# Graph network kernel: the gather space cleared by ScalarE, in-degree matmuls between the histogram's, degree roots stored during it, row codes loaded first

## The edit

- The clearing of `early` (in 14 parts) and of eleven small tiles moves from GpSimd memsets to ScalarE activations with scale 0.
- The splitting of the two bias rows moves from VectorE, after the histogram, to GpSimd, ahead of the gathers. SyncE stores and reloads them at once.
- The 98 in-degree matmuls of each half no longer stand in a block. Two or three follow each of the first 38 histogram matmuls of a half, and a half begins at the 1st and at the 41st histogram matmul.
- The reciprocal of the in-degrees, their transposes, the root and its three parts stand between histogram steps 80 and 98 and not behind step 98. Six of the twelve stores of the roots are issued by ScalarE, six by SyncE.
- SyncE loads the row codes of the first groups and x of the first group ahead of the stores of the roots.
- `count_i` and `low_i` move to other tiles.

```diff
+        CLEANS = 14
+        TURN, LAST = 40, 80
 def fast_sync(sp):
+            sp.wait_ge(padded, 11)
+            sp.wait_ge(bias_parts, 1)
+            (6 stores to bias_tab, wait, 8 loads of bdiag)
             sp.wait_ge(rows_set, 1)
             sp.dma_start(srow_tab, srows16[0:G, :, :]...).then_inc(rows_saved, 16)
...
                 if s == 0:
-                    (6 stores to bias_tab)
-                    sp.wait_ge(root_parts, 1)
-                    (12 stores to root_tab)
                     sp.wait_ge(rows_saved, 16)
-                    (8 loads of bdiag)
-                    sp.wait_ge(root_saved, 16 * 12)
...
                         load(g, fx, (x, hs_tab, x1_tab)[s], ph.x_in)
...
+                            if s == 0 and isinstance(g.g, int) and g.g == 0:
+                                sp.wait_ge(root_parts, 1)
+                                for k in range(3):
+                                    roots_out(sp, k, (2, 3))
+                                sp.wait_ge(root_saved, 16 * 12)
                             sp.dma_start(fq[g.r][0:9 * B, :], root_tab...).then_inc(ph.q_in[g.r], 16)
 def fast_pool(pool):
-            nc.gpsimd.memset(early_flat, 0.0).then_inc(f_clean, 1)
-            (11 memsets of small tiles)
-            pool.wait_ge(f_clean, 1)
+            pool.wait_ge(loaded, 16 * LOADS)
+            for l, row in enumerate((b1b, b2b)):
+                step(nc.gpsimd.tensor_copy(bparts[:, l, 0, :], row[0:1, :]))
+                step(nc.gpsimd.tensor_tensor(vres[:, 0, :], row[0:1, :], bparts[:, l, 0, :], ALU.subtract))
+                step(nc.gpsimd.tensor_copy(bparts[:, l, 1, :], vres[:, 0, :]))
+                step(nc.gpsimd.tensor_tensor(vres[:, 1, :], vres[:, 0, :], bparts[:, l, 1, :], ALU.subtract))
+                step(nc.gpsimd.tensor_copy(bparts[:, l, 2, :], vres[:, 1, :]))
+            pool.sem_inc(bias_parts, 1)
+            pool.wait_ge(f_clean, CLEANS)
             pool.wait_ge(slots_set, 1)
 def fast_vector(dve, n):
             places(0)
-            for t in range(24):
+            for t in range(TURN):
                 hots(t, t % 4)
             dve.wait_ge(f_in, 1)
             places(1)
-            for t in range(24, NC):
+            for t in range(TURN, LAST):
                 hots(t, t % 4)
             dve.wait_ge(f_in, 2)
             step(nc.vector.tensor_scalar(deg_in, pD[0][:, 0:G * B], 1.0, None, ALU.add))
             nc.vector.reciprocal(ndst[:, :], deg_in).then_inc(f_recip, 1)
+            for t in range(LAST, LAST + 6):
+                hots(t, t % 4)
+            dve.wait_ge(f_degt, 1)
+            (copy to degT16)
+            for t in range(LAST + 6, LAST + 10):
+                hots(t, t % 4)
+            dve.wait_ge(root_set, 1)
+            (five operations that make rparts)
+            for t in range(LAST + 10, NC):
+                hots(t, t % 4)
             dve.wait_ge(f_hist, NC)
...
-            (copy to degT16; ten operations that make bparts; five that make rparts)
             dve.wait_ge(f_norm, 2)
 def fast_scalar(act):
+            width = early_flat.shape[1] // CLEANS
+            for k in range(CLEANS):
+                nc.scalar.activation(early_flat[:, k * width:(k + 1) * width]..., ones[:, :]...to_broadcast(...), ACT.Copy, scale=0.0).then_inc(f_clean, 1)
+            (the same for fd, fq, bdiag, vdeg, vedge)
             act.wait_ge(f_recip, 1)
             nc.scalar.activation(ndst[:, :], ndst[:, :], ACT.Sqrt).then_inc(f_norm, 1)
+            act.wait_ge(f_degt, 1)
+            act.wait_ge(f_deg16, 1)
+            nc.scalar.activation(rootT, pB[0]..., ACT.Sqrt).then_inc(root_set, 1)
+            act.wait_ge(root_parts, 1)
+            for k in range(3):
+                roots_out(act, k, (0, 1))
 def fast_tensor(pe):
-            degrees_in(0)
-            for t in range(24):
-                hist(t, t % 4, start=t == 0)
-            degrees_in(1)
-            for t in range(24, NC):
-                hist(t, t % 4, stop=t == NC - 1)
-            (wait for f_recip, four transposes)
+            for t in range(NC):
+                hist(t, t % 4, start=t == 0, stop=t == NC - 1)
+                h, k = divmod(t, TURN)
+                if h < 2 and k < TURN - 2:
+                    if k == 0:
+                        pe.wait_ge(f_hp, h + 1)
+                    last = degrees_in(h, G * k // (TURN - 2), G * (k + 1) // (TURN - 2))
+                    if k == TURN - 3:
+                        last.then_inc(f_in, 1)
+                if t == LAST + 2:
+                    (wait for f_recip, four transposes)
```

More of the change, by code:

```diff
@@ L286, in gnn @@
         row_codes = [t[:, :, :].rearrange("p h g -> p (h g)").bitcast(BF16)[:, 0:2 * SLOTS].rearrange("p (h n) -> p h n", h=2) for t in (kT, t0, t1, t2)]
-        count_i = code_space[0][:, 0:G * B].bitcast(I32)
-        low_i = code_space[1][:, 0:G * B].bitcast(I32)
+        count_i = flat(xT[0])[:, 0:G * B].bitcast(I32)
+        low_i = flat(xT[1])[:, 0:G * B].bitcast(I32)
         count_low, count_high = hotc[0][:, 0, :], hotc[0][:, 1, :]
@@ L307, in gnn @@
         ranked = own("ranked"); rank_off = own("rank_off"); ends_set = own("ends_set"); starts_summed = own("starts_summed")
-        rows_placed = own("rows_placed"); packed_dense = own("packed_dense"); dense_set = own("dense_set"); dense_turned = own("dense_turned"); starts_set = own("starts_set"); starts_turned = own("starts_turned")
+        rows_placed = own("rows_placed"); packed_dense = own("packed_dense"); dense_set = own("dense_set"); dense_turned = own("dense_turned"); starts_turned = own("starts_turned")
         picks_set = own("picks_set"); tiles_picked = own("tiles_picked"); checked = own("checked"); check_sum = own("check_sum")
@@ L314, in gnn @@
         f_clean = own("f_clean"); padded = own("padded"); root_set = own("root_set"); root_parts = own("root_parts"); root_saved = own("root_saved")
-        bias_parts = own("bias_parts"); bias_saved = own("bias_saved"); bias_in = own("bias_in"); both_set = own("both_set"); rows_set = own("rows_set"); rows_saved = own("rows_saved"); counts_split = own("counts_split");
+        bias_parts = own("bias_parts"); bias_saved = own("bias_saved"); bias_in = own("bias_in"); both_set = own("both_set"); rows_set = own("rows_set"); rows_saved = own("rows_saved"); counts_split = own("counts_split"); bias_step = own("bias_step")
         class Phase:
@@ L726, in slow_tensor, with roots_out @@
                 groups(pe, mm)
-        def fast_sync(sp):
+        def roots_out(eng, k, chunks):
+            for c in chunks:
+                m = min(P, G * B - c * P)
+                eng.dma_start(root_tab[c * P:c * P + m, 3 * k:3 * k + 3, :],
+                              rparts[k][0:m, c, :].rearrange("c (o p) -> c o p", o=1).to_broadcast([m, 3, P])).then_inc(root_saved, 16)
+        def fast_sync(sp):
+            sp.wait_ge(padded, 11)
+            sp.wait_ge(bias_parts, 1)
+            for l in range(2):
+                for k in range(3):
+                    sp.dma_start(bias_tab[l:l + 1, 3 * k:3 * k + 3, :], bparts[:, l, :, :]).then_inc(bias_saved, 16)
+            sp.wait_ge(bias_saved, 16 * 6)
+            for l in range(2):
+                for i in range(B):
+                    sp.dma_start(bdiag[9 * i:9 * i + 9, l, i * D:(i + 1) * D], bias_tab[l]).then_inc(bias_in, 16)
             sp.wait_ge(rows_set, 1)
@@ L735, in fast_sync @@
                 if s == 0:
[L736 to L740, removed]
-                    sp.wait_ge(root_parts, 1)
[L742 to L746, removed]
-                    sp.wait_ge(rows_saved, 16)
[L748 to L751, removed]
-                    sp.wait_ge(root_saved, 16 * 12)
+                    sp.wait_ge(rows_saved, 16)
                 if s == 1:
@@ L825, in fast_pool, with step @@
         def fast_pool(pool):
-            nc.gpsimd.memset(early_flat, 0.0).then_inc(f_clean, 1)
[L828 to L834, removed]
-            pool.wait_ge(f_clean, 1)
+            pool.wait_ge(loaded, 16 * LOADS)
+            done = 0
+            def step(ins):
+                nonlocal done
+                done += 1
+                ins.then_inc(bias_step, 1)
+                pool.wait_ge(bias_step, done)
+            for l, row in enumerate((b1b, b2b)):
[6 more added lines that the diff above has]
+            pool.wait_ge(f_clean, CLEANS)
             pool.wait_ge(slots_set, 1)
@@ L1009, in fast_vector @@
             nc.vector.reciprocal(ndst[:, :], deg_in).then_inc(f_recip, 1)
+            for t in range(LAST, LAST + 6):
+                hots(t, t % 4)
+            dve.wait_ge(f_degt, 1)
+            nc.vector.tensor_copy(degT16[:, :, :], pB[0][:, :].rearrange("p (c q) -> p c q", c=4)).then_inc(f_deg16, 1)
+            for t in range(LAST + 6, LAST + 10):
+                hots(t, t % 4)
+            dve.wait_ge(root_set, 1)
+            step(nc.vector.tensor_copy(rparts[0], rootT))
+            step(nc.vector.tensor_tensor(rootT, rootT, rparts[0], ALU.subtract))
```

(48 more changed lines are left out.)

## What the kernel has to compute

```python
def _graphconv(h, src_idx, dst_idx, W, b, n_nodes):
    deg_out = segment_sum(ones, src_idx);  deg_in = segment_sum(ones, dst_idx)
    norm_src = rsqrt(maximum(deg_out, 1)); norm_dst = rsqrt(maximum(deg_in, 1))
    msgs = (h * norm_src[:, None])[src_idx]
    agg = segment_sum(msgs, dst_idx)
    return agg * norm_dst[:, None] @ W + b

h = relu(_graphconv(x, src, dst, W1, b1)); h = relu(_graphconv(h, src, dst, W2, b2))
x = _layernorm(x + h)
edge_new = relu(concat([x[src], x[dst]]) @ We1 + be1) @ We2 + be2
agg = segment_sum(edge_new, dst)
mesh_new = relu(concat([x, agg]) @ Wn1 + bn1) @ Wn2 + bn2
return _layernorm(x + (x + mesh_new))
```

## Where the time went without the edit

| | |
|---|---|
| median of 3 runs | 1478.43 us |
| the profiled execution: its own time, span of the trace | 1477.16 us, 1475.4 us |
| TensorE busy, VectorE busy | 1240.7 us (84%), 1202.7 us (82%) |
| ScalarE busy, GpSimd busy | 954.2 us (65%), 874.4 us (59%) |
| busy from 0 to 90 us: TensorE, VectorE, ScalarE | 8.83, 75.76, 1.28 us |
| busy from 90 to 160 us: TensorE, VectorE, ScalarE | 46.07, 60.67, 0.00 us |
| busy from 160 to 187 us: TensorE, VectorE, ScalarE | 1.88, 14.09, 1.66 us |
| busy from 300 to 500 us (stage 0): TensorE, VectorE | 198.43, 169.10 us |
| ScalarE copy of 128x512 f32, mean of one | 585 ns |
| first gather of stage 0 on GpSimd | at 92.98 us |

### One profiled run, no edit

How to read it: one execution, slowest core, us unless ns; L and a number is a source line. 1 busy time by engine, 2 the same in 40 slices (tenths; PEclk the granted TensorE clock), 3 DMA queues, 4 the chain that set the end, 5 groups by cost and what they waited for, 6 DMA issues and landing times.

```text
span 1475.4 us, 36460 instructions
## 1 busy us (share of the span) xinstructions
PE 1240.7 (84%) x7786; PEld 934.6 (63%) x7786; DVE 1202.7 (82%) x4569; ACT 954.2 (65%) x2650; POOL 874.4 (59%) x825
## 2 busy tenths in 40 slices
PE   1036389999999787877877499999999999999997
PEld 0022067877877676666666367777777777777774
DVE  7988778888888589999999658777778877777776
ACT  0000057777777577777777557777777777777776
POOL 5248777777000177776777277766666666666660
PEclk9997699999999899999999889999999999999999
DMA  1000257777666578888888513333333333333331
GB/s 35 0 9 22 52 167 212 212 216 210 191 193 187 173 237 265 265 263 263 266 262 262 193 54 110 109 108 105 103 102 106 105 108 107 108 108 107 107 105 71
DMA packets 154744, 216.87 MB, mean 147 GB/s; under 512 B 45230, under 2 KB 60240, under 8 KB 154696
## 3 DMA queue, kind: packets, MB, share of 16 engines
q1 hardware_dynamic: 129608, 190.52, 41.4%
q0 software_dynamic: 25088, 25.85, 7.3%
HBM read 163.80 MB, written 78.04 MB: 164 GB/s over the span
## 4 chain that ended last, share of the span: by engine, by line
PE 67%; DVE 20%; issue 5%; ACT 4%; DMA 2%; SPq 1%; DVEq 0%; ACTq 0%; POOL 0%; POOLq 0%
PE pA L1374 8%; PE pD L1454 6%; PE pB L1421 6%; PE pC L1460 6%; PE pC L1462 6%; PE pB L1416 5%; PE pA L1388 5%; PE pC L1374 4%; PE pB L1427 3%; PE pB L1426 3%; DVE fst L1130 3%; PE pA L1396 3%; PE pA L1397 3%; DVE early L1122 2%; DVE fhot L1113 2%
## 5 line engine op out<-in xcount | busy, mean ns | idle before, releaser
L853 POOL DMA_INDIRECT early<-in_x_dram,sidx x196 | 216.1, 1102 | 107.1 <-issue 95.3
L853 POOL DMA_INDIRECT ga<-hs_tab,sidx x100 | 114.9, 1149 | 184.4 <-DMA hs_tab<-go 138.6
L1416 PEld LDWEIGHTS pB<-w,aT 128*128 128x128 f32 x1568 | 205.9, 192 | 23.3
L1416 PE MATMUL pB<-w,aT 128*128 128x128 f32 x1568 | 206.6, 275 | 0.0
L1236 ACT COPY aT<-pA 128x512 f32<-128x512 f32 x196 | 114.7, 585 | 89.2 <-PE pA L1374 85.1
L853 POOL DMA_INDIRECT ga<-x_tab,sidx x100 | 101.3, 1013 | 92.8 <-issue 70.6
L1190 DVE TENSOR_TENSOR aT<-pC,early 128x512 f32<-128x512 f32 x98 | 67.8, 692 | 87.8 <-PE pC L1374 87.8
L853 POOL DMA_INDIRECT late<-hs_tab,sidx x96 | 111.4, 1160 | 40.6 <-issue 40.6
L853 POOL DMA_INDIRECT late<-x_tab,sidx x96 | 96.8, 1009 | 61.8 <-issue 61.5
L1224 ACT ACTIVATE go<-early,fnm,frs 128x128 f32<-128x128 f32 x300 | 125.7, 486 | 1.9 <-DVE fnm L1106 1.9
L853 POOL DMA_INDIRECT ga<-x_tab,didx x100 | 104.9, 1049 | 30.5 <-issue 30.5
(11 more groups left out here) (284 smaller groups left out, 3532.0 us busy)
## 6 DMA issues: line engine op xcount, KB each, us to landing
early<-in_x_dram SPq DMA_DIRECT2D x97, 256.0 KB
hs_tab<-go SPq DMA_DIRECT2D x50, 256.0 KB
gx<-hs_tab SPq DMA_DIRECT2D x50, 256.0 KB
x_tab<-go SPq DMA_DIRECT2D x50, 256.0 KB, 2.9
gx<-x_tab SPq DMA_DIRECT2D x50, 256.0 KB
gx<-in_x_dram SPq DMA_DIRECT2D x49, 256.0 KB
out_dram<-go SPq DMA_DIRECT2D x49, 256.0 KB, 2.5
late<-in_x_dram SPq DMA_DIRECT2D x48, 256.0 KB
```

What stands on the lines that cost most here:

```text
L853: nc.gpsimd.indirect_dma_start(out=dest, out_offset=None, in_=(x, hs_tab, x1_tab)[s][:, :], in_offset=bass.IndirectOffsetOnAxis(ap=index, ...
L1416: last = nc.tensor.matmul(pB[g.b][:, i * P:(i + 1) * P], aT[g.b][:, i * P:(i + 1) * P], (w1 if s == 0 else w2)[:, :], start=False, stop=i ...
```

## A guess before measuring

VectorE was taken to bound the preamble and TensorE an unchanged stage 0. Savings of 20.7, 8.7 and 14.3 us sum to 43.7 us; less 2 us, 1478.4 - 41.7 gives about 1437 us, range 1428 to 1450 us.

## Measured

Change in run time: -1.8%.

The changed kernel takes 1452.20 us (median of 4 runs, 1451.41 to 1452.84) against 1478.62 us before in the same comparison: a ratio of 0.982, with a 95% interval of 0.9808 to 0.9832. It is faster by 26.4 us; 41.7 us were forecast, and the time lies above the range of 1428 to 1450 us. The span of the trace fell from 1475.4 to 1450.3 us.

The account below looks back on a forecast made before the run.

Parts of the forecast that it names:

- its three terms: VectorE's preamble path: clear to ScalarE 20.7 us, in-degree matmuls spread 8.7 us, bias split and row-code wait gone 14.3 us.
- Moving the clear from GpSimd to ScalarE: Preamble: VectorE's two-element operation falls from 20.93 to some 0.2 us, so 20.7 us go; first gather moves to about 72 us.
- The end of the preamble: Before stage 0: bias split (2.9 us) and wait for row codes queued behind stores (11.42 us) leave VectorE, 14.3 us.
- The step that failed: Histogram: in-degree matmuls spread between steps remove VectorE's idle 4.35 and 4.34 us during their blocks, 8.7 us.
- a part of 2 us: Preamble allowance against the gain: GpSimd's ten bias operations may delay VectorE, and histogram steps with in-degree matmuls may lengthen.
- The clock: Histogram: steps that carry in-degree matmuls may be a little longer while the clock is low, within the 2 us allowance.
- The rival of the forecast: Stage 0: earlier gathers overlap its loads; a dozen more 4.3 us row-code waits cost 52 us, 1487 us; slower: 0.03.

## Review

### Why the prediction was wrong: two of its three terms held

**Main cause of the measured gain.** Moving the clear from GpSimd to ScalarE is worth 20.6 us of the 26.4 us: with the memset alone put back on GpSimd the changed kernel took 1472.75 us instead of 1452.20 us. While GpSimd cleared 25088 columns (21.01 us), a VectorE operation on two elements took 20.93 us, and with the clear on ScalarE it takes 0.22 us. The forecast had 20.7 us for this. The Trainium skill, "SBUF — State Buffer", section "SBUF: two separate sides", says that GpSimd and a VectorE operation in a two-port mode share a pair of ports, which the one that starts first holds for its whole instruction while the other is blocked, and that ScalarE is outside this. The traces agree, with 20.93 us beside 21.01 us, and no such row beside ScalarE's 22.32 us; whether the operation on two elements runs in such a mode, no row shows.

**The end of the preamble** was right as well. The forecast said that 2.9 us of bias work and an 11.42 us wait for row codes leave VectorE's path, 14.3 us. Between the last histogram step and stage 0 VectorE needed 185.74 - 162.26 = 23.5 us before and needs 159.83 - 154.14 = 5.7 us after. Of the 17.8 us, some 3.4 us are the root parts and a copy, which only moved ahead into the histogram: 14.4 us are left. This part was read from the two traces and not undone by itself, but a difference of runs bears it out: with the in-degree matmuls in two blocks, the changed kernel took 34.6 us less than the kernel before (1443.22 against 1477.85 us), and less the 20.6 us of the clear that is 14.0 us.

**The step that failed** is the one that spread the in-degree matmuls: "spread out they fit between histogram steps: 8.7 us", with longer steps priced at a part of 2 us. Spreading removed two VectorE waits of 4.35 us, as said, and made the 76 histogram steps that carry in-degree matmuls 0.67 us long instead of 0.44 us, which is 76 x 0.23 = 17.5 us. Instead of 8.7 us won, about 9 us were lost: with the matmuls in two blocks again and all else as changed, the kernel took 1443.22 us instead of 1452.20 us, 9.0 us less. With 20.7 + 14.4 - 9 = 26.1 us the account closes.

That they fit had been judged without a price for going from one kind of matmul to the other. In a block 98 in-degree matmuls take 5.39 us (0.055 us each); between histogram matmuls, at the low clock of this stretch, each visit costs some 0.2 us more, because the in-degree matmuls have weights of 64 columns and the histogram's have 128. In the changed kernel the 64-column weights start to load only 0.44 us after the histogram matmul has started, with TensorE's weight loader idle for 0.34 us behind no wait that the profile shows; with 128-column weights the load starts 0.01 us after it, and the in-degree matmuls 0.30 us after it. Some time is lost on the way back too: two in-degree matmuls hold up the next histogram matmul for 0.20 us, and not 0.11 us. Two more runs show that it is the visit and the width. With seven chunks of 14 in each half instead of 38 small ones, so 62 visits fewer, the kernel took 1439.32 us: 0.21 us for each visit saved. With the same matmuls in the same 76 places, but with weights of 128 columns, it took 1430.05 us, 22.2 us less, and VectorE waited for nothing in the histogram. Some 3.4 us of the 22.2 (76 x 0.045) are not TensorE's: VectorE's own step was 0.39 us there and not 0.44 us, for a reason that stays open. So the idea of the step was sound and its form was not; that kernel is 47.7 us faster than the kernel before (ratio 0.9677), which is more than the 41.7 us that were forecast. The Trainium skill, "TensorEngine Tiling (Array Packing)", section "Key Properties", says that a change of the tiling mode drains TensorE. It gives no figure, and the profile names no mode; if 64-column weights between 128-column ones are such a change, the runs here agree, and put about 0.2 us on one visit and return.

**The clock** was named in the forecast as worth a part of 2 us, and it is a part of the loss. In the changed kernel a histogram matmul lasts 0.51 us through all the mixed steps, where the kernel before reached 0.34 us after the block and some dense histogram matmuls. With dense filler matmuls ahead of each half the steps began at 2.4 GHz with 0.34 us and 0.43 to 0.46 us a step, and went over into a stretch with a granted clock of 0.50, in which a matmul took 0.51 us and a step 0.67 us again; the kernel took 1446.95 us. So at 2.4 GHz the mixed steps would have been near VectorE's 0.44 us; but in this mixed work the clock fell, and a warm start did not last. Nor is the low clock enough by itself: in the run with 128-column weights the first 15 histogram matmuls took 0.49 to 0.51 us, and 13 steps of that stretch were 0.40 us each, no longer than VectorE's own. There the clock also rose during the mixed steps, to 0.34 us a matmul; in the second half of that histogram the granted clock reads 0.50 from 101.9 to 104 us and 1.00 from 110 to 118 us. The loss came with weights of 64 columns and the low clock together, and weights of 128 columns removed both.

**The rival of the forecast**, that earlier gathers would make row-code loads hold the chain a dozen times more, did not come. The chain that ended last has these five loads in stage 0 of the changed kernel, two of row codes (`kT`) and three of x (`gx`) (start us, duration us, what):

```profile
186.94 4.54 DMA kT<-srow_tab
...
197.57 4.34 DMA gx<-in_x_dram
...
225.26 4.73 DMA kT<-srow_tab
...
264.47 4.49 DMA gx<-in_x_dram
...
287.13 4.56 DMA gx<-in_x_dram
```

The kernel before had three of 4.30 to 4.70 us, all of row codes. Two more did not lengthen the rest of the kernel by more than 0.8 us (1290.5 against 1289.7 us from the start of stage 0).

### What to carry to other kernels

When a tiny operation lasts exactly as long as a large one of another engine, suspect that it waits for it: move the large one to another engine and see, as here 20.93 us became 0.22 us. Before small matmuls are spread between large ones, give both the same weight width, and price them by a stretch in which the two kinds alternate, not by a block of one kind. Then compare the sum with the step of the engine that feeds them: 0.67 us against 0.44 us would have told the result.

### What the runs showed of the hardware that was not expected

- The record of the granted clock read 1.00 for the whole preamble of the changed kernel, and yet a 392-column histogram matmul took 0.51 us there, as long as at a granted 0.50 in the filler run, and not 0.34 us. In a stretch that TensorE entered from idle, durations of equal matmuls tell the level better than the record.
- In the filler run the granted clock was 0.50 in a stretch of mixed steps in which the profile has TensorE busy for 15.50 of 15.50 us. A busy row alone does not tell the clock.
- In the run with 128-column weights VectorE's own step was 0.39 us (39 steps in 15.35 us from 78.63 to 93.98 us) and not the 0.44 us of the kernel before, where every third one-hot took 0.45 instead of 0.31 us. A GpSimd gather took 1363 ns there from 72 to 150 us, against 1204 ns with the two blocks (72 to 156 us). Why the two engines share the time in another way was not tried.
